# Delta rule with the transition matrices of all chunks made in advance, and an mLSTM with row-tiled scores

### What does this kernel compute?

```python
def step(S, inp):                       # delta rule, one token of one head
    k_t, v_t, q_t = inp
    S = lam * S
    u = beta * (v_t - jnp.einsum('kv,k->v', S, k_t))
    S = S + k_t[:, None] * u[None, :]
    o = jnp.einsum('kv,k->v', S, q_t)
    return (S, o)
...
y = static_out + o_dyn                  # then a layer norm of its own
...
D = jnp.exp(log_D - max_log_D)          # mLSTM
qk = jnp.einsum('bhsd,bhtd->bhst', qh, kh) / jnp.sqrt(jnp.float32(DH))
C = qk * D
normalizer = jnp.maximum(jnp.abs(jnp.sum(C, axis=-1, keepdims=True)), jnp.exp(-max_log_D))
h = jnp.einsum('bhst,bhtd->bhsd', C / (normalizer + EPS), vh)
mean = jnp.mean(h, axis=-1, keepdims=True)
var = jnp.mean((h - mean) ** 2, axis=-1, keepdims=True)
h_norm = (h - mean) * jax.lax.rsqrt(var + 1e-05)
```

### What does the change do?

In the delta rule the transition matrix of every chunk (decay times identity, plus keys times X1) is made in PSUM by TensorE and masked to SBUF by VectorE. A chain step is then one accumulated group of products (`inputs` and `advance`) and one masked VectorE operation into a ring of states. U is read out of the ring into PSUM beside the chain (`seeds` and `read_states`), with tokens on the partitions, so the copies of U and the two passes through DRAM are gone. VectorE now substitutes 10 chunks and GpSimd 6. The four loads of x in the keys' layout are replaced by a transpose on VectorE.

In the mLSTM the scores contract over the 32 rows of a head alone, two heads at a time into four PSUM banks, and the zeroed copies of the queries are gone. The values are centred by a product with a constant matrix, so the subtraction of the mean per head is gone. Matmuls whose result is not used (`keep_warm`) are added at four places.

```diff
...
+        ring = tmp[:, 0:T].rearrange("p (s b c) -> p s b c", s=8, b=NB)
+        xb = sb("xb", [P, NT, D])
+        kt32 = xT
+        X0t, X1t = (a[:, :, :].rearrange("p n (i d) -> p (n i) d", d=32) for a in (aN, zN))
+        Mt = [xb[:, :, :].rearrange("p j (b d) -> p j b d", b=NB), xT[:, :].rearrange("p (j b d) -> p j b d", b=NB, d=32)]
+        lamI = sb("lamI", [P, 32])
...
-        J_DVE = 8
-        ch_u = sem("chain_u_ps")
-        ch_us = sem("chain_u_sb")
+        J_DVE = 10
...
-            e.wait_ge(ch_us, NJ)
...
+        def keep_warm(bank, n):
+            for _ in range(n):
+                nc.tensor.matmul(ps[:, bank, :], ident_bf, cb[:, 0:512], start=True, stop=True)
...
+        M_ps = ps[:, 2:6, :].rearrange("p q (j b d) -> p (q j) b d", b=NB, d=32)
...
+            def halves(a, j0, j1):
+                return a.rearrange("p (b i e t) -> p b i e t", b=NB, e=2, t=C)[:, :, j0 // 2:j1 // 2]
+            def split_chunks(src, j0, j1):
+                for i in range(2):
+                    e.copy(halves(X1h[:, i, :], j0, j1)[:, :, :, i, :], halves(src, j0, j1)[:, :, :, i, :]).then_inc(fs_sb, 1)
 
             e.wait_ge(fs_ok, 1)
-            for a in range(2):
-                e.copy(chunks(X[:, a, :], 0, J_DVE), chunks(X_ps[a], 0, J_DVE)).then_inc(fs_sb, 1)
+            e.copy(chunks(X[:, 0, :], 0, J_DVE), chunks(X_ps[0], 0, J_DVE)).then_inc(fs_sb, 1)
+            e.wait_ge(tok_ok, 1)
+            e.wait_ge(pool_init, 1)
+            split_chunks(X_ps[1], 0, J_DVE)
+            e.wait_ge(fs_late, 1)
+            split_chunks(X[:, 1, :], J_DVE, NJ)
+            EARLY["act_values"](e)
...
-            for j in range(NJ):
...
+            def turn_chunks(dst, src, j0, j1):
+                e.transpose(dst.rearrange("p (b i) d -> p b (i d)", b=NB)[:, :, j0 * C:j1 * C],
+                            src.rearrange("p (b t) -> p b t", b=NB)[:, :, j0 * C:j1 * C]).then_inc(tok_ok, 1)
+            def take_transitions(group, j0, j1):
+                e.wait_ge(m_ps, group)
+                e.tensor_tensor(Mt[j0 // 8][:, j0 % 8:j0 % 8 + j1 - j0].rearrange("p j b d -> p (j b) d"),
+                                M_ps[:, j0:j1].rearrange("p j b d -> p (j b) d"),
+                                K("hm32").unsqueeze(1).broadcast_to([P, NB * (j1 - j0), 32]), ALU.mult).then_inc(m_sb, 1)
+            e.wait_ge(fs_ok, 1)
+            turn_chunks(X1t, X_ps[1], 0, J_DVE)
+            e.wait_ge(fs_sb, 1)
+            turn_chunks(X0t, X_ps[0], 0, J_DVE)
+            take_transitions(1, 0, 4)
+            for j in range(NJ - 1):
                 e.wait_ge(ch_s, j + 1)
-                t3 = tmp[:, 0:NB * 32].rearrange("p (b c) -> p b c", b=NB)
-                done(e.tensor_tensor(t3, ps[:, 4:8, 0:32], K("hm32").unsqueeze(1).broadcast_to([P, NB, 32]), ALU.mult))
-                e.scalar_tensor_tensor(S4[:, :, :], S4[:, :, :], pwt[:, C - 1:C], t3, ALU.mult, ALU.add).then_inc(ch_ss, 1)
+                e.tensor_tensor(ring[:, (j + 1) % 8], ps[:, j % 2, 0:P].rearrange("p (b c) -> p b c", b=NB),
+                                K("hm32").unsqueeze(1).broadcast_to([P, NB, 32]), ALU.mult).then_inc(ch_ss, 1)
+                if j == 1:
+                    take_transitions(2, 4, 8)
+                if j == 3:
+                    take_transitions(3, 8, J_DVE)
+                if j == 7:
+                    e.wait_ge(fs_late, 1)
+                    turn_chunks(X1t, X[:, 1, :], J_DVE, NJ)
+                    turn_chunks(X0t, X[:, 0, :], J_DVE, NJ)
+                if j == 8:
+                    take_transitions(4, J_DVE, NJ)
...
-            e.wait_ge(fs_sb, 2)
...
+            e.wait_ge(scal_ok, 1)
+            e.wait_ge(n_sb, 2 * N_LAGS)
+            quarters = [slice(32 * g, 32 * g + 32) for g in range(4)]
+            for bank in range(4):
+                for q in quarters:
+                    e.matmul(ps[q, 2 + bank, :].rearrange("p (k d) -> p k d", d=32), lamI[q, :],
+                             K("id32")[q].unsqueeze(1).broadcast_to([32, 16, 32]), start=True, stop=False, skip_group_check=True)
+            def transitions(i):
                 for b in range(NB):
-                    for g in range(4):
...
+                    for q in quarters:
+                        m = e.matmul(M_ps[q, 2 * i:2 * i + 2, b, :], X1t[q, 8 * b + i, :], kd[q, :, 8 * b + i, :],
+                                     start=False, stop=True, skip_group_check=True)
+                return m
+            def inputs(j):
                 for b in range(NB):
-                    q = slice(32 * b, 32 * b + C)
...
+                    for q in quarters:
+                        m = e.matmul(ps[q, j % 2, 32 * b:32 * b + 32], kd[q, j % 2, 8 * b + j // 2, :], X0t[q, 8 * b + j // 2, :],
+                                     start=(b == 0), stop=(j == 0), skip_group_check=True)
+                return m
+            def advance(j):
+                for b in range(NB):
+                    for q in quarters:
+                        m = e.matmul(ps[q, j % 2, 32 * b:32 * b + 32], Mt[j // 8][q, j % 8, b, :], ring[q, j % 8, b, :],
+                                     start=False, stop=True, skip_group_check=True)
                 m.then_inc(ch_s, 1)
-            e.wait_ge(ch_us, NJ)
...
+            def seeds(odd):
+                for n in range(odd, NT, 2):
+                    for g, q in enumerate(quarters):
+                        e.matmul(ps[:, UBANK[g], 32 * n:32 * n + 32], X[q, 0, n * P:(n + 1) * P], K("id32")[q],
+                                 start=(n == 0), stop=False, skip_group_check=True)
+            def read_states(j):
+                for b in range(NB):
+                    i, t0 = j // 2, b * S + (j // 2) * 32
+                    o = slice(32 * (i % 4), 32 * (i % 4) + 32)
+                    n = 2 * b + i // 4
+                    for g, q in enumerate(quarters):
+                        m = e.matmul(ps[o, UBANK[g], 32 * n:32 * n + 32], X1h[q, j % 2, t0:t0 + 32], ring[q, j % 8, b, :],
+                                     start=False, stop=True, skip_group_check=True)
+                return m
+            def values(n):
+                return e.matmul(ps[:, 4 + n // 4, (n % 4) * P:(n % 4 + 1) * P], kT[:, n * P:(n + 1) * P], W0[:, :],
+                                start=True, stop=True)
+            e.wait_ge(kd_ok, 2)
+            e.wait_ge(tok_ok, 1)
+            transitions(0)
+            transitions(1).then_inc(m_ps, 1)
+            e.wait_ge(tok_ok, 2)
+            e.wait_ge(fs_sb, 1)
+            inputs(0).then_inc(ch_s, 1)
+            for i in range(2, J_DVE // 2):
+                m = transitions(i)
+                if i >= 3:
+                    m.then_inc(m_ps, 1)
+            for j in range(1, NJ):
+                if j < NJ - 1:
+                    inputs(j)
+                e.wait_ge(ch_ss, j)
+                if j in (1, 4, 8, J_DVE):
+                    e.wait_ge(m_sb, 1 + (1, 4, 8, J_DVE).index(j))
+                if j < NJ - 1:
+                    advance(j)
+                if j == 3:
+                    e.wait_ge(m_sb, 2)
+                    e.wait_ge(fs_sb, 3)
+                    seeds(0)
+                if j == 8:
+                    e.wait_ge(tok_ok, 4)
+                    for i in range(J_DVE // 2, NJ // 2):
+                        m = transitions(i)
+                    m.then_inc(m_ps, 1)
+                    seeds(1)
+                if 3 <= j:
+                    if j - 2 == J_DVE:
+                        e.wait_ge(fs_sb, 5)
+                    read_states(j - 2)
+                if j >= NJ - 4:
+                    values(2 * (j - NJ + 4))
+                    m = values(2 * (j - NJ + 4) + 1)
             m.then_inc(vn_ps, 1)
+            read_states(NJ - 2)
+            read_states(NJ - 1).then_inc(ut_ps, 1)
             EARLY["pe_gates"](e)
+            keep_warm(1, 30)
...
-            EARLY["dve_gates"](e)
             e.wait_ge(vn_ps, 1)
+            e.wait_ge(ut_ps, 1)
+            for g in range(4):
+                done(e.tensor_tensor(aN[:, :, 32 * g:32 * g + 32].rearrange("p n (h k) -> p n h k", k=DH),
+                                     ps[:, UBANK[g], 0:S].rearrange("p (n h k) -> p n h k", n=NT, k=DH),
+                                     kap[:, :].rearrange("p (n h) -> p n h", n=NT)[:, :, 4 * g:4 * g + 4].unsqueeze(3).broadcast_to([P, NT, 4, DH]),
+                                     ALU.mult), wait=(g == 3))
             for h in range(2):
                 q = slice(4 * h, 4 * h + 4)
-                e.wait_ge(u_in[h], 16)
...
+                done(e.scalar_tensor_tensor(zN[:, q, :], ps[:, 4 + h, :].rearrange("p (n d) -> p n d", d=D), 2.0, aN[:, q, :],
                                             ALU.mult, ALU.subtract))
...
-                e.scalar_tensor_tensor(CT[:, k % 4, :], ps[:, 2 + k % 2, 0:384], float(XD) ** -0.5, Dm[:, k % 2, :],
+                e.scalar_tensor_tensor(CT[:, k % 4, :], ps[:, SCORES[k % 4], 0:384], float(XD) ** -0.5, Dm[:, k % 2, :],
...
```

(135 more changed lines are left out.)

23 lines of the change are left out of this document (removed).

### What does the profiler show before the change?

How to read it: one execution, slowest core, us unless ns; L and a number is a source line. 1 busy time by engine, 2 the same in 40 slices (tenths; PEclk the granted TensorE clock), 3 DMA queues, 4 the chain that set the end, 5 groups by cost and what they waited for, 6 DMA issues and landing times.

```text
span 497.5 us, 8218 instructions
## 1 busy us (share of the span) xinstructions
PE 309.0 (62%) x3271; PEld 196.4 (39%) x3271; DVE 250.8 (50%) x667; ACT 160.2 (32%) x287; POOL 96.7 (19%) x121
## 2 busy tenths in 40 slices
PE   1930113554349907067806875389878859999993
PEld 0530012334238805067704655124444334444453
DVE  3489872333753895136515696488766053200004
ACT  4697200000234513023502221204646843311121
POOL 0059994000500000761051020610000000000000
PEclk9985555556558965568965995556999997999998
DMA  7996005004000020160292027350210000000001
GB/s 128 251 288 153 1 6 196 4 4 86 1 1 0 1 74 0 42 175 17 77 204 60 1 68 161 47 55 3 48 21 3 1 1 1 0 0 0 1 0 42
DMA packets 43061, 27.66 MB, mean 56 GB/s; under 512 B 5840, under 2 KB 40656, under 8 KB 42832
## 3 DMA queue, kind: packets, MB, share of 16 engines
q1 hardware_dynamic: 42512, 26.09, 22.4%
q0 software_dynamic: 512, 1.05, 0.7%
HBM read 16.16 MB, written 5.11 MB: 43 GB/s over the span
## 4 chain that ended last, share of the span: by engine, by line
PE 54%; DVE 24%; DMA 8%; issue 6%; ACT 3%; POOL 2%; SPq 1%; DVEq 0%; ACTq 0%
PE ps L1838 11%; PE ps L1548 4%; PE ps L1583 3%; DVE work L394 3%; DVE S L528 3%; PE ps L544 3%; PE ps L1038 3%; PE ps L1028 2%; PE ps L1571 2%; PE ps L363 2%; DVE ps L401 2%; PE ps L884 2%; PE ps L576 2%; PE ps L1828 2%; DMA W<-in_W0T 2%
## 5 line engine op out<-in xcount | busy, mean ns | idle before, releaser
L1838 PE MATMUL ps<-work,arena 128*128 128x512 f32 x128 | 55.1, 593 | 0.0
L1645 ACT ACTIVATE work<-ps 128x512 f32<-128x512 f32 x64 | 36.3, 598 | 42.9 <-PE ps L1571 42.7
L1699 DVE TENSOR_REDUCE mS<-ps 128x2 f32<-128x512 f32 x64 | 40.2, 680 | 11.2 <-PE ps L1548 11.2
L363 PE MATMUL ps<-cst,xN 128*128 128x128 f32 x40 | 10.3, 414 | 47.7 <-DVE xN L336 47.7
L1838 PEld LDWEIGHTS ps<-work,arena 128*128 128x128 f32 x128 | 24.4, 190 | 30.6 <-issue 30.6
L306 ACT ACTIVATE rs_t<-mv,cst 128x8 f32<-128x8 f32 (+1 forms) x9 | 2.7, 300 | 104.5 <-DVE mv L328 104.5
L347 DVE TENSOR_TENSOR zN<-ps,xN 128x512 f32<-128x512 f32 x4 | 2.8, 690 | 60.1 <-PE ps L1847 59.8
L557 PE MATMUL ps<-cst,work 32*16 32x32 f32 x512 | 10.1, 230 | 31.2 <-ACT work L468 27.6
L394 POOL TENSOR_TENSOR work<-arena,work 128x480 f32<-128x480 f32 (+14 forms) x30 | 23.7, 829 | 29.5 <-DVEq L514 29.5
L363 PEld LDWEIGHTS ps<-cst,xN 128*128 128x128 f32 x40 | 6.8, 176 | 50.6 <-issue 31.1
L1864 ACT ACTIVATE work<-ps,fsc 128x512 f32<-128x512 f32 x16 | 10.3, 687 | 45.9 <-PE ps L1838 45.9
(11 more groups left out here) (292 smaller groups left out, 714.5 us busy)
## 6 DMA issues: line engine op xcount, KB each, us to landing
arena<-zero SPq DMA_DIRECT2D x2, 1024.0 KB, 10.2
w<-in_w SPq DMA_DIRECT2D x1, 1792.0 KB, 12.3
w<-in_w SPq DMA_DIRECT2D x2, 896.0 KB, 9.3
xs_scr<-zero SPq DMA_DIRECT2D x1, 1344.0 KB, 7.2
arena<-xs_scr SPq DMA_DIRECT2D x3, 448.0 KB, 4.7
ys_scr<-arena SPq DMA_DIRECT2D x2, 576.0 KB, 3.4
arena<-in_h1T SPq DMA_DIRECT2D x1, 1024.0 KB, 5.7
arena<-in_h2T SPq DMA_DIRECT2D x1, 1024.0 KB, 7.7
```

The costliest lines, as they stand in the source:

```text
L363: nc.tensor.transpose(ps[:, banks[h], (n % 4) * P:(n % 4 + 1) * P], src[:, n, :], K("ident")).then_inc(xt_ps, 1)
L1645: e.activation(Pb[:, t % 8, :], ps[:, lbank(t), :], ACT.Exp).then_inc(ap_sb, 1)
L1699: e.tensor_reduce(mS[:, b % 2, 4 * hp + f:4 * hp + f + 3:2], ps[:, SBANK[s % 3], :].rearrange("p (h k) -> p h k", h=2), AX.X, ALU.max, neg ...
L1838: i = e.matmul(ps[:, j % 8, :], wt[:, k, m * P:(m + 1) * P], src[:, blk, k, :], start=(k == 0), stop=(k == 3))
```

### How fast was the old version?

| what | us |
|---|---|
| time, median of 3 runs | 498.99 |
| lowest and highest | 498.18 and 503.23 |
| profiled execution, its own time | 499.39 |
| its span | 497.5 |
| PE busy | 309.0 (62%) |
| DVE busy | 250.8 (50%) |
| ACT busy | 160.2 (32%) |
| POOL busy | 96.7 (19%) |

### Faster or slower?

Run time went down by 2.8%.

| what | before | after |
|---|---|---|
| time, median of 4 (us) | 498.72 | 484.33 |
| lowest and highest (us) | 498.18 and 503.23 | 482.08 and 485.45 |
| profiled execution, its own time and its span (us) | 499.39 and 497.5 | 482.08 and 480.2 |

The ratio is 0.9722, with a 95% interval of 0.9684 to 0.976: the kernel became 14.4 us faster, where 26 us were forecast. A ratio leaves out the executions that fell in a slower state; where only two were left none is given, and the profile of the narrowed reads is of a slower one.

The account below looks back on a forecast made before the run. Bounds: the delta rule's serial chain from 56 to 120 us, and TensorE in the mLSTM's head loop. Gains of 19 (chain), 4 (scores), 2 (tail) and 1 us (fillers) sum to 26: 473 us, between 464 and 485.

Parts of the forecast that it names:

- the delta rule's chain: Delta rule: 30 us for the steps, some 5 more for transitions, seeds and values; U ready near 100, 19 us gained.
- The terms of the mLSTM: mLSTM: 4 us from the head loop's scores, 2 us from the tail, 1 us net from the filler matmuls.
- The chain's step: Delta rule: one step takes 1.9 us instead of 2.7, bound by TensorE's issue, with one group and one VectorE operation waiting.
- the way to a slower kernel: Whole kernel: starved small matmuls cost both round trips and thirty fillers overrun the normalisation; about 505 us, chance of slower 0.03.
- The stalled state update: Delta rule: VectorE's update with two SBUF operands took 11.04 us while GpSimd substituted; a masked product out of PSUM replaces it.
- Fillers: mLSTM gates: filler matmuls lift the clock from 0.5 for the gate products, worth 2 us, less delays: 1 us net.
- Tiled scores: mLSTM head loop: two heads side by side halve the 10 us put on scores, some kept by waits: 4 us gained.
- The mLSTM's tail: mLSTM tail: three passes per half-norm leave, the two large ones 0.43 us each: 2 us gained.

Follow-up runs that it names:

- the narrowed reads: The changed kernel with each of the 240 matmuls that read U out writing 8 columns instead of 32: 486.12 us, ratio 0.9732.

### Why the kernel became 14.4 us faster and not 26

The gain adds up from three stretches: the delta rule's U is ready 5.0 us earlier, the mLSTM's head loop is 5.9 us shorter and its tail 2.7 us, while the gates are 0.4 us longer; about 1 us more lies behind these and has no cause here. The largest part, the head loop, comes from shorter score matmuls that run at full clock, and needs the unused filler matmuls for that clock: without them the loop took 35.0 us instead of 20.2, and the kernel gained nothing. The main cause of what is missing from 26 us is the delta rule's chain. The forecast gave it about 35 us in all, and it took 52.0, because the chain goes at one pace before and after the change: 128 matmul records of TensorE every 3.5 to 3.8 us, however few waits for VectorE lie between them. So U came 5.0 us earlier and not 19. The terms of the mLSTM were forecast at 7 us together and gave 8.2, but by another way than the forecast's: they hang on the clock of the head loop. The measured 484.3 us lies 0.7 us inside the end of the range, 464 to 485, and that is in part luck, since the forecast had not asked at which clock the loop would run.

**The chain's step, forecast at 1.9 us and "bound by TensorE's issue": the step that failed.** The forecast took TensorE's busy time, 1.4 us per step, and added some gaps. But TensorE runs 128 matmul records, stands idle with no wait that the profile shows, and goes on, with one 16 KB transfer on the instruction queue for each such burst. Bursts begin 3.5 to 3.8 us apart in the changed kernel and 3.7 to 3.8 us apart in the kernel before. The stall is not a fixed cost: a burst of 1.93 us was followed by 1.53 us of it, and one of 3.12 us, with four larger matmul records in it, by 0.61 us. The cost goes by records, whatever the dependences are:

| chain | matmul records | us | ns per record |
|---|---|---|---|
| before, with the product left in PSUM | 1472 | 45.7 | 31.0 |
| after | 1745 | 52.0 | 29.8 |
| after, reads of U a quarter as wide | 1745 | 52.6 | 30.1 |
| after, without the reads of U | 1266 | 40.3 | 31.8 |

Fewer columns changed nothing, and fewer matmuls changed the time in proportion. A step of the old chain has 96 records and took 2.7 us; a step of the new one also has 96, and the transitions and seeds come on top. So a round trip less per step gained nothing: what was wait for VectorE became idle time at the end of each burst. The new chain gives back 7 us of passes through DRAM and an 11 us stall, and pays with 273 more records (about 8 us at 30 ns) and a start 5 us later, because VectorE substitutes ten chunks instead of eight (to 61 us instead of 56).

That the bursts wait for their instructions to arrive is the reading that fits the count and the one transfer per burst; no run changed the instructions' bytes or their transfers alone. The forecast had named it, as the way to a slower kernel of about 505 us: small matmuls starved of instructions that cost as much as the two round trips, and thirty fillers that run past the normalisation. The first half came true. The second did not: the thirty fillers ended at 127.85 us, as the last pass of the normalisation ran, and that stretch took 12.93 us instead of 12.92.

The Trainium skill ("TensorE: Matmul & The Clock Gate", section "Wait — 56ns, not 53.3ns?") states a floor of about 25 ns from matmul to matmul, from which an estimate for 96 records would be 2.4 us. The trace does not agree that this is what binds: inside a burst 128 records took 1.88 us, 15 ns each, and the rest of the period is idle. The Trainium skill also says ("Runtime: NRT & Kernel Launch", section "Instruction fetch mechanics") that crossing a 16 KiB block of instructions is mostly hidden; here TensorE stood still for 1.5 to 2.0 us after most bursts of the steps, so the measurement decides.

**The stalled state update, about 11 us: rightly read.** In the kernel before, one update on VectorE with two SBUF operands took 11.04 us while GpSimd was working in SBUF. With its product left in PSUM, one line of the old chain, it took 0.36 us, and the kernel's ratio was 0.9816 (0.9721 to 0.9912), some 9 us. That old chain with its one-line edit has U ready at 109.97 us, 4.8 us before the new one. By the Trainium skill ("SBUF — State Buffer", section "Who interferes with whom") a VectorE instruction with two SBUF inputs contends with a GpSimd instruction that reads SBUF; this pair of kernels agrees, with 11.04 us against 0.36.

**Fillers, 1 us net forecast: the head loop's clock depends on them.** The forecast counted what a higher clock saves in the few gate matmuls, less the delay. There the two cancel: the gates took 15.3 us with the fillers, at a granted clock of 0.78, and 15.4 without them, at 0.50 (14.9 in the kernel before), since ten of the fillers hold TensorE for 1.3 us after the next operand is ready. What the fillers did was to have the head loop start and stay at full clock (2.4 GHz): 1.00 granted and 20.2 us, against 0.50 granted (1.2 GHz) and 35.0 us in the changed kernel without them. That kernel takes 496.6 us, 12.3 us more, a ratio to the kernel before of 0.9967 (0.9924 to 1.0011). Its loop is 9 us longer than the 26.0 of the kernel before, and that takes away what the chain and the tail had gained.

**Tiled scores, 4 us forecast: about that at full clock, a loss without it.** Put alone into the kernel before, they gave a ratio of 1.006 (0.9999 to 1.0122), and the head loop grew from 26.0 to 28.7 us. In the kernel before, full-width score matmuls began the loop at half clock and had full clock from about 153 us on (granted 0.90 over the loop). With 32-row scores the clock came up only near 167 us, for 0.71 over the loop. With scores and fillers together in the kernel before, the loop took 21.5 us at 1.00. At full clock the loop then took 2.66 us per pair of heads, where the old scores took 3.10 at the same clock; over eight pairs that is an estimated 3.5 us. So the size was near the forecast, but the forecast lacked its condition, and the 5.9 us that the loop lost need both. That the 32-row matmuls themselves hold the clock down is a reading of these loops and was not tried by itself, nor were fillers with the old scores.

**The mLSTM's tail, 2 us forecast: 2.7 us.** Its length went from 13.57 to 10.92 us. Here the passes on VectorE that were taken out, the mean's reduction, scaling and subtraction, were on the path, as was said; they took 1.1 us in each of the two halves that follow the loop. Another 0.2 us in each comes from a pass less in the division by the normaliser, which the forecast did not count.

**Left open.** Two stalls at the chain's start are longer, 2.92 and 2.70 us. The first falls in the 9 us or so in which weights are loaded at up to 385 GB/s and the second at their end, and the one of 3.50 us in the kernel before falls in the same loads; that the loads delay the instructions was not tried. Why TensorE goes on only about 2 to 3 us after a transfer is not shown either.

### What carries over to other kernels?

Count a stage's TensorE instructions before its dependences: where many small matmuls run for 128 records and then idle in step with the instruction queue's transfers, the stage costs about 30 ns per record here. Fewer matmuls shortened it; narrower ones and a removed round trip did not. When a change makes TensorE's work smaller, look at the granted clock of the stretch afterwards, since the same edit of the scores went from a loss of 2.7 us in the loop to a gain of 4.5 with 51 matmuls whose result nobody reads. And look for one long row on VectorE while GpSimd is busy: moving one operand to PSUM gained some 9 us in one line.
